# The ffn layer norm's output as a scalar-tensor-tensor instruction with a broadcast operand, in place of a tensor-scalar with two pointers

### What does this kernel compute?

```python
def _layernorm(x, axis=-1, eps=1e-05):
    m = jnp.mean(x, axis=axis, keepdims=True)
    v = jnp.var(x, axis=axis, keepdims=True)
    return (x - m) / jnp.sqrt(v + eps)

h = tok(x, ...)                       # (16, 256, 192)
h = h + attn(_layernorm(h), ...)
h = h + ffn(_layernorm(h), ...)       # patch tokens: gelu(xn @ W1 + b1) @ W2 + b2
```

### What does the change do?

The subtraction of the mean and the product with the inverse deviation stay in one VectorE instruction per block of tokens. In the old form both factors are pointers to one value per partition. In the new form the inverse deviation is a tensor operand: its one value per partition is read 192 times by a broadcast along the row. Operands, order, waits and signals are otherwise the same.

```diff
                     for c in range(NC):
-                        last = V.tensor_scalar(xn[:, c, :], hr[:, c, :], mv_n[:, c, 0:1], sc_n[:, 1, c:c + 1],
-                                               ALU.subtract, ALU.mult)
+                        last = V.scalar_tensor_tensor(xn[:, c, :], hr[:, c, :], mv_n[:, c, 0:1],
+                                                      sc_n[:, 1, c:c + 1].broadcast_to([128, C]), ALU.subtract, ALU.mult)
                     last.then_inc(xn_done, 1)
```

### Where does the old version spend its time?

One profiled execution on the slowest core, in us unless ns is written; L12 is line 12 of the kernel. 1 busy time (PEld: TensorE's weight loads), 2 busy tenths in 40 slices (PEclk: granted clock), 3 DMA queues, 4 the chain that ended last, 5 costly groups with the idle time before them and its releaser, 6 DMA issues.

```text
span 542.0 us, 11386 instructions
## 1 busy us (share of the span) xinstructions
PE 471.7 (87%) x4044; PEld 373.4 (69%) x4044; DVE 422.2 (78%) x1096; ACT 295.7 (55%) x498; POOL 168.6 (31%) x250
## 2 busy tenths in 40 slices
PE   1990165969999999999999999999999999998897
PEld 1990143546868787777778687878686868675796
DVE  5460258697999999999999999999999999975212
ACT  0320022627576766767576767676757585755212
POOL 5777320123232332324141414141413232313200
PEclk9996558779999999999999999999999999999999
DMA  7554690000000000000000000000000000000000
GB/s 177 116 141 85 150 292 6 2 2 1 2 15 5 14 8 12 14 3 15 0 15 0 15 0 15 0 15 1 14 1 14 1 14 3 15 3 15 15 21 7
DMA packets 12614, 16.86 MB, mean 31 GB/s; under 512 B 2594, under 2 KB 11608, under 8 KB 12360
## 3 DMA queue, kind: packets, MB, share of 16 engines
q1 hardware_dynamic: 10104, 13.61, 9.5%
q0 software_dynamic: 1424, 2.07, 2.0%
q10 hardware_dynamic: 1056, 0.79, 0.6%
HBM read 11.47 MB, written 3.15 MB: 27 GB/s over the span
## 4 chain that ended last, share of the span: by engine, by line
PE 55%; DVE 15%; POOL 15%; issue 12%; DMA 1%; ACT 1%; POOLq 0%; DVEq 0%; SPq 0%; ACTq 0%
PE PS L959 48%; POOL gath L388 6%; DVE xn L880 4%; DVE negmax L709 2%; POOL sc_n L433 2%; PE PS L1292 2%; POOL part L426 2%; POOL stack L287 2%; PE PS L1134 2%; PE PS L1283 1%; DVE stack L843 1%; PE PS L1146 1%; DVE o_sb L720 1%; DVE r_p L698 1%; POOL aw_sb L372 1%
## 5 line engine op out<-in xcount | busy, mean ns | idle before, releaser
L959 PE MATMUL PS<-qk 96*128 96x256 bf16 (+1 forms) x768 | 116.4, 280 | 10.7 <-DMA qk<-shiftT 5.3
L709 DVE TENSOR_REDUCE negmax<-PS 128x4 f32<-128x1024 f32 x96 | 115.1, 1218 | 5.4 <-PE PS L959 2.9
L487 ACT ACTIVATE probs<-PS 128x1024 f32<-128x1024 f32 x96 | 93.9, 1032 | 27.1 <-PE PS L959 26.8
L959 PEld LDWEIGHTS PS<-qk 96*128 96x128 bf16 (+1 forms) x768 | 70.2, 99 | 43.7 <-issue 26.4
L959 PE MATMUL PS<-xnT,mw_sb 96*128 96x250 f32 x384 | 93.3, 375 | 0.7 <-ACT xnT L555 0.7
L959 PEld LDWEIGHTS PS<-xnT,mw_sb 96*128 96x128 f32 x384 | 67.5, 190 | 7.5 <-ACT xnT L555 1.2
L959 PE MATMUL PS<-mw_sb,hid 128*128 128x192 f32 x384 | 71.8, 332 | 0.3 <-issue 0.3
L477 ACT ACTIVATE hid<-PS,mb_sb 128x250 f32<-128x250 f32 x96 | 45.0, 469 | 47.2 <-PE PS L959 47.1
L959 PEld LDWEIGHTS PS<-mw_sb,hid 128*128 128x128 f32 x384 | 61.3, 190 | 2.2 <-issue 0.4
L404 POOL TENSOR_TENSOR sc_q<-sc_q,neg_half 128x2 f32<-128x2 f32 x16 | 12.8, 803 | 158.8 <-DVE sc_q L771 158.8
L959 PE MATMUL PS<-probs,vals 128*32 128x256 f32 x768 | 52.6, 392 | 4.6 <-DVE h_all L853 4.3
(11 more groups left out here) (163 smaller groups left out, 699.0 us busy)
## 6 DMA issues: line engine op xcount, KB each, us to landing
aw_sb<-in_aw SPq DMA_DIRECT2D x2, 2880.0 KB
out<-o_sb SPq DMA_DIRECT2D x16, 96.0 KB, 3.3
out<-o_sb SPq DMA_DIRECT2D x16, 91.5 KB
mw_sb<-in_mw SPq DMA_DIRECT2D x2, 576.0 KB
hid<-in_x SPq DMA_DIRECT2D x1, 768.0 KB, 7.5
zall<-aw_sb ACTq DMA_DIRECT2D x2, 384.0 KB
zall<-h_all SPq DMA_DIRECT2D x16, 36.0 KB
gath<-in_x,idx_sb POOLq DMA_INDIRECT x32
```

The lines of the kernel that those rows point to most:

```text
L487: nc.scalar.activation(probs[:, u % 4, :, :, :].rearrange("p a c n -> p (a c n)"), PS[:, 2 * (u % 2):2 * (u % 2) + 2, :].rearrange("p a n ...
L709: V.tensor_reduce(negmax[:, 2 * u:2 * u + 2, :], PS[:, 2 * (u % 2):2 * (u % 2) + 2, :].rearrange("p a (c n) -> p a c n", c=NC), AX.X, ALU. ...
L959: return T.matmul(o_, l, r, start=first, stop=final)
```

### How long did it take before?

| What | Value |
|---|---|
| Median time of 3 runs | 542.96 us (540.73 to 543.7) |
| Span of the profiled execution | 542.0 us |
| TensorE matmul busy (PE) | 471.7 us, 87% |
| TensorE weight load busy (PEld) | 373.4 us, 69% |
| VectorE busy (DVE) | 422.2 us, 78% |
| ScalarE busy (ACT) | 295.7 us, 55% |
| GpSimd busy (POOL) | 168.6 us, 31% |
| Share of the chain that ended last: TensorE | 55% |
| Share of that chain: the two instructions that write xn, line 880 | 4% |
| TensorE idle ahead of the transposes of xn, line 1292, all 16 images | 5.7 us |

### What happened to the run time?

About level: a run takes 0.46% more time than it did.

The changed kernel took 544.57 us (median; 543.43 to 546.98), against 542.78 us before (540.24 to 543.96), 16 runs of each. The ratio is 1.0046 with a 95% interval of 1.0028 to 1.0064: slower by some 2.5 us (1.5 to 3.5). The two medians alone are 1.8 us apart, the two means 2.6.

What follows compares the result with a forecast made beforehand. The prediction took the chain GpSimd, VectorE's xn pair, TensorE's transposes as bounding where the change acts; 0.09 to 0.2 us per image, times 16, adds 1.5 to 3.2 us, giving 545.0 us, range 541.0 to 547.5.

Steps and rivals of the forecast that it cites:

- A lone instruction is short, and the first of each pair is held until GpSimd's sum is done: VectorE's xn pair: a lone old instruction takes 366 ns, the slowest 1044, seemingly held until GpSimd finishes hb.
- The new form is held as well, since it reads two tensors from SBUF: First new xn instruction on VectorE: held beside GpSimd's hb, ending 0.05 to 0.16 us later than the old one.
- The sum: VectorE's xn pair: later first end plus some 0.04 us for the second, 0.09 to 0.2 us per image, times 16.
- The price of the other side: Broadcast operand does not collide: pair about 0.75 us, TensorE's 0.21 us gap closes, 539.5 us; faster by over 0.5%: 0.14.

### Why was the prediction right?

The main cause of the measured 0.46% is that the new form is held behind GpSimd's sum hb just as the old one was, and that it is longer itself. Of the two VectorE instructions per image that write xn, one per block of tokens, the first went from 1044 to 1146 ns at its longest and the second from 366 to 404 at its shortest; the pair grew from 1.33 to 1.47 us, TensorE waits for it, and the period from image to image grew from 26.04 to 26.18 us.

- *A lone instruction is short, and the first of each pair is held until GpSimd's sum is done.* Right in the main, for both forms. With that sum moved behind the pair, the new form took 409 to 420 ns each and the kernel 531.4 us; the old form took 371 to 381 ns each and the kernel 530.9 us. "Until it is done" is not exact: the first instruction ends 0.12 us behind the recorded end of the sum in the old form and 0.21 in the new one, less than the 0.37 and 0.40 that it takes by itself.
- *The new form is held as well, since it reads two tensors from SBUF.* Right. It was read from one row of another line, a subtraction of two SBUF tensors that took 1260 ns beside GpSimd and 542 ns elsewhere. The proof came from taking the second tensor from PSUM, with the sum still beside the pair: 405 to 415 ns each, no hold, 532.5 us. (That kernel leaves out the product with the inverse deviation and multiplies by another factor.) The Trainium skill, "SBUF — State Buffer", section "Who interferes with whom", says the same in both directions: a VectorE instruction with two SBUF inputs contends with a GpSimd instruction that reads SBUF, and one with at most one SBUF input, outside the two-port modes, does not. The trace agrees, 1146 ns against 410. The old form is held too, 1044 ns against 371 to 381, though it reads one tensor and two pointers; why, the prediction does not say and no run separates.
- *The sum: 0.05 to 0.16 us more for the first instruction, 0.04 for the second, 0.09 to 0.2 us per image, 1.5 to 3.2 us in all.* The first measured 0.10, the second 0.04, the period 0.14. With the new form in the first block alone the period was 26.12 to 26.13 us, so that block carries 0.08 to 0.09 of it. How the 0.05 to 0.16 came out of the rows, the prediction does not say. Of the measured 0.10, 0.04 is what the longer form costs with the sum out of the way (416 against 376 ns in the median); where the other 0.06 comes from stays open.
- *What the sum left out.* The 14 periods up to the last image but one grew by 2.0 us, as forecast. But the profiled executions were 2.8 to 3.3 us longer from the first xn to the end (413.95 and 414.3 against 411.0 and 411.1), and 0.9 of that goes with TensorE's clock, which the sum put at nothing. That the measured 2.5 us still lies inside 1.5 to 3.2 is in part luck. Near the end, where few images are left in the pipeline, TensorE idles until xn comes: 2.33 to 2.34 us in two profiles of the old kernel, 2.46 to 2.47 in two of the new one. Behind the longer gap the granted clock fell (0.88 over the stretch of 13.7 us, and 0.50 for two microseconds of it in the profile that was read in stretches of 1 us), behind the shorter one it stayed at 1.00, and the stretch took 13.74 us and not 12.69. With the new form in the first block alone the gap was 2.43 us and the clock fell too. That the fall belongs to the change is what these five profiles suggest. Whether the gap's length brings it or its moment, 1.3 to 2.3 us later after the first xn, stays open: no run changed one alone.
- *The price of the other side, a pair that is not held, as 0.21 us per image and 3.5 us in all.* This step was wrong by a factor of three. TensorE's recorded idle time of 0.21 us was taken for all that an earlier xn could give back. Without the hold the old form's period fell by 0.65 us and the kernel by some 11 us. TensorE's weight loads, which run beside its matmuls, point to the rest: with the hold they stood still for 0.36 us until xn and for another 0.27 behind the transposes, 0.63 together; with the sum moved neither gap is marked. The match is not exact: with the second tensor from PSUM a gap of 0.17 us stayed, and the period was as short as with the sum moved. The forecast did not suffer, since it held this side unlikely. The three kernels without a hold were then expected at 537.5 to 541.5 us, by the same step; they took 530.9 to 532.5.

### What carries over to other kernels?

A VectorE instruction that is far longer at one place than at another is read beside GpSimd's timeline first: here 0.7 us of each pair was a hold, and neither form of the instruction escaped it, while moving GpSimd's sum, which nobody waited for yet, gave 2%. When an operation is exchanged to escape such a hold, count the tensors that it reads from SBUF: with two it was held here, with one of them in PSUM it was not. One tensor is no safe sign by itself, since the old form had one and was held. And where TensorE waits, look at the gaps of its weight loads on both sides of the wait, not at the matmuls' idle time alone.

### What did the runs show of the hardware?

- A broadcast operand, one value per partition read 192 times, did not escape the hold: 1133 to 1146 ns beside GpSimd, 404 ns by itself, against 412 for the instruction of the same shape with a full second tensor. GpSimd's sum took its 1.00 us beside it either way.
- About 0.1 us more of idle time ahead of a burst, ending 1.3 to 2.3 us later, came with a fall of TensorE's granted clock to 0.88 over 13.7 us in three profiles of three (to 0.50, that is from 2.4 to 1.2 GHz, at its lowest in the one that was read in stretches of 1 us), and with none in both profiles of the old kernel. It cost 0.9 us, as much as six images' longer pairs.
- The same code took from 127.5 to 130.9 us up to the first xn in eight profiles: 127.5 to 128.7 us in the five with a granted clock of 0.70 to 0.80 from 90 to 100 us, 130.5 to 130.9 in the three with 0.50 to 0.51. A span of one execution would have shown 0.4 us for a change that costs 2.5.
